# Four-layer attention kernel: causal term in row groups of 32, bias row and residual added by VectorE, key mask carried beside the maxima, new order of work

## What was changed

- Causal term (layer 1): one matmul over 128 partitions for each of four stacks becomes two rounds of four matmuls over 32 partitions each, every one in its own row group; `one_part` and `causal_part` hold the two halves of identity and mask, copied to all four row groups by VectorE in the set-up.
- Key mask (layer 3) in the transposed scores: its matmul falls away. The mask stands as one further row in `spread_pen` (row 0 of a group), against a row of ones in the split maxima, whose rows move by one; VectorE makes `spread_pen` once a turn. The mask matmul of the other scores stays.
- Layer 2 score bias: the matmul of one row falls away; `s2_bias` holds it on all partitions, and VectorE adds it while it moves the scores out of PSUM into prob2, which maxima and exponentials then read.
- Layer 3 residual: the matmuls with the identity become transposes into the second half of the region, and VectorE adds them and b_out in an operation of its own.
- All four ORDER tables and ROOMY are new. In the loop, f3_1 moves to the next pass, xnT_0, fold_k_0 and y1T_0 from the end of a pass to the start of the next.

```diff
     "loop": {
-        "tensor": ("fold_k_1 y1T_1 xnT_1 h1_0 s0_0 f1_0 s0_1 s2_0 h1_1 fold_v_1 fold_v_0 p2T_0 f1_1 ctx1 o2_0 s2_1 p0T_0 p2T_1 "
-                   "s3_0 o0_0 o2_1 p0T_1 max3_0 s3_1 o0_1 st3_0 max3_1 q1_0 st3_1 pv3_0 s1_0 pv3_1 q1_1 at3_0 at3_1 s1_1 a3T_0 "
-                   "max1_0 w3_0 a3T_1 st1_0 max1_1 w3_1 st1_1 pv1_0 ctx3 pv1_1 y3T_0 y3T_1 at1_0 ctxT+ h3_0 at1_1 h3_1 xnT_0+ f3_0 "
-                   "f3_1 fold_k_0+ y1T_0+"),
-        "vector": ("stats4- y1T_0 fold_k_0 fold_k_1 y1T_1 squares xnT_1 s0_00 s0_01 f1_0 s0_10 s2_0 s0_11 rsum2_0 sums0_0 f1_1 "
-                   "ctx1 s2_1 o2_0 rsum2_1 sums0_1 s3_0 o2_1 mask s3_1 o0_0 o0_1 max3_1 s1_0 at3_0 at3_1 s1_1 w3_0 max1_1 w3_1 "
-                   "stats3 ctx3 y3T_0 at1_0 y3T_1 at1_1 stats1 xnT_0+ f3_1 f3_0"),
...
+        "tensor": ("xnT_0 fold_k_0 y1T_0 fold_k_1 y1T_1 h1_0 xnT_1 s0_0 f1_0 s0_1 s2_0 f3_1- h1_1 fold_v_0 fold_v_1 p2T_0 f1_1 "
+                   "ctx1 s2_1 o2_0 p0T_0 p2T_1 s3_0 o2_1 o0_0 p0T_1 max3_0 s3_1 o0_1 st3_0 max3_1 q1_0 st3_1 pv3_0 s1_0 pv3_1 "
+                   "at3_0 q1_1 at3_1 max1_0 s1_1 a3T_1 a3T_0 w3_1 st1_0 w3_0 max1_1 st1_1 ctx3 pv1_0 pv1_1 y3T_0 y3T_1 at1_0 ctxT+ "
+                   "h3_0 at1_1 h3_1 f3_0"),
+        "vector": ("squares y1T_0 fold_k_0 fold_k_1 xnT_1 y1T_1 s0_00 s0_01 f1_0 s0_10 s2_0 s0_11 rsum2_0 sums0_0 f1_1 ctx1 s2_1 "
+                   "f3_1- o2_0 rsum2_1 sums0_1 s3_0 o2_1 stats4- s3_1 mask o0_0 o0_1 max3_1 s1_0 at3_0 at3_1 s1_1 w3_1 w3_0 stats3 "
+                   "ctx3 y3T_0 at1_0 y3T_1 at1_1 stats1 f3_0 xnT_0+"),
...
     },
...
-    "loop": ("at3_0 ctxT f1_0 f1_1 f3_0 f3_1 o0_1 pv1_0 pv1_1 q1_1 s2_1 xnT_0 y3T_0 y3T_1").split(),
+    "loop": ("ctx1 ctxT f1_1 f3_0 max1_0 o0_1 pv1_0 pv1_1 q1_1 s2_1 xnT_0 y3T_0 y3T_1").split(),
...
         ident = sb("ident", [P, P])
-        ident_bf = sb("ident_bf", [P, P], bf16)
-        ones_row = sb("ones_row", [1, P])
+        one_part = sb("one_part", [P, 2, P], bf16)
         rep_id = probT["3"][0:DH, 0, 7, 0:D].rearrange("p (h d) -> p h d", d=DH)
         head_of = sb("head_of", [P, HEADS])
         stack_head = sb("stack_head", [P, STACKS])
-        spread = sb("spread", [P, HEADS, KL], f32r)
-        causal = sb("causal", [P, 2, KL], bf16)
+        spread, spread_pen = sb("spread", [P, STACKS, KL], f32r), sb("spread_pen", [P, G, STACKS, KL], f32r)
+        at_first = sb("at_first", [P, 1])
+        causal_part = sb("causal_part", [P, 2, 2, KL], bf16)
...
-                               pattern=[[-1, P]], channel_multiplier=1)
+            for n in range(2):
+                pool.affine_select(out=one_part[:, n, :], in_=one_part[:, n, :], compare_op=ALU.not_equal, fill=1.0, base=n * GROUP,
+                                   pattern=[[-1, P]], channel_multiplier=1)
+                pool.affine_select(out=causal_part[:, n, :, :], in_=causal_part[:, n, :, :], compare_op=ALU.is_ge, fill=CAUSAL_FILL,
+                                   base=n * GROUP, pattern=[[0, 2], [-1, KL]], channel_multiplier=1)
             pool.affine_select(out=rep_id[:, :, :], in_=rep_id[:, :, :], compare_op=ALU.not_equal, fill=1.0, base=0,
...
                     ps, free, b = opened(("ctx_k3", 0, 0))
                     if turn > 0:
                         dve.wait_ge(k_blocks_ready["3"], turn * G)
-                    dve.tensor_scalar(pen[:, :, :, :], m01[:, :].rearrange("p (g k) -> p g k", k=KL).unsqueeze(2).broadcast_to([P, G, 2, KL]),
-                                      1.0, -MASK_FILL, ALU.subtract, ALU.mult)
+                    link(dve.tensor_scalar(pen[:, :, :], m01[:, :].rearrange("p (g k) -> p g k", k=KL),
+                                           1.0, -MASK_FILL, ALU.subtract, ALU.mult))
                     dve.tensor_tensor(out=kT["3"][:, :], in0=ps[:, 0:D], in1=m01[:, :], op=ALU.mult).then_inc(kT_ready["3"], 1)
+
+                    for g in SEQS:
+                        dve.scalar_tensor_tensor(out=spread_pen[:, g, :, :], in0=pen[:, g, :].unsqueeze(1).broadcast_to([P, STACKS, KL]),
+                                                 scalar=at_first[:, 0:1], in1=spread[:, :, :].bitcast(f32), op0=ALU.mult, op1=ALU.add)
                     dve.tensor_scalar(fold2[:, :], ps[:, D:2 * D], c2[:, 0:1], None, ALU.add)
-                    dve.tensor_scalar(s2_row[:, :], ps[0:1, 2 * D:3 * D], c2[0:1, 2:3], None, ALU.add).then_inc(free, 1)
+                    dve.tensor_scalar(s2_bias[:, :], ps[:, 2 * D:3 * D], c2[:, 2:3], None, ALU.add).then_inc(free, 1)
...
-            setup(dve.tensor_copy(spread[:, :, :], spread_f))
+            spread_sum = junk[:, 0:2, :].rearrange("p a n -> p (a n)").rearrange("p (a k) -> p a k", k=KL)
+            setup(dve.reduce_sum(spread_sum, spread_f.rearrange("p (s a) k -> p a k s", a=4), axis=AX.X))
+            setup(dve.tensor_copy(spread[:, :, :], spread_sum))
+            for s in range(1, STACKS):
+                dve.tensor_copy(one_part[s * GROUP:(s + 1) * GROUP, :, :], one_part[0:GROUP, :, :])
+                dve.tensor_copy(causal_part[s * GROUP:(s + 1) * GROUP, :, :, :], causal_part[0:GROUP, :, :, :])
             for s in range(STACKS):
                 dve.memset(first_row[s * GROUP:s * GROUP + 1, :], 1.0)
+                dve.memset(at_first[s * GROUP:s * GROUP + 1, :], 1.0)
...
-                    hi, lo = (nmax_hl[l][:, g, :, :, 4 * n:4 * n + 4] for n in range(2))
+                    hi, lo = (nmax_hl[l][:, g, :, :, 4 * n + 1:4 * n + 5] for n in range(2))
...
                 def maxima2(g):
-                    ps, _, b = opened(("s2", g, 0))
-                    dve.tensor_reduce(out=nmax2[:, g, :], in_=ps[:, 0:TILES * KL].rearrange("p (t k) -> p t k", k=KL),
+                    ps, free, b = opened(("s2", g, 0))
+                    dve.tensor_tensor(out=prob2[:, g, :, :], in0=ps[:, 0:TILES * KL].rearrange("p (t k) -> p t k", k=KL),
+                                      in1=s2_bias[:, g * KL:(g + 1) * KL].unsqueeze(1).broadcast_to([P, TILES, KL]),
+                                      op=ALU.add).then_inc(free, 1)
+                    dve.wait_ge(free, b.is_drained())
+                    dve.tensor_reduce(out=nmax2[:, g, :], in_=prob2[:, g, :, :],
                                       op=ALU.max, axis=AX.X, negate=True).then_inc(nmax2_ready, 1)
 
                 def normalise2(g):
-                    b = burst("s2", g, 0)
...
                 def out3(g):
                     ps, free, b = opened(("w3", g, 0))
-                    dve.tensor_tensor(out=pre["3"][:, g, :, :], in0=tiles_of(ps), in1=row("b_out").unsqueeze(1).broadcast_to([P, TILES, D]),
+                    link(dve.tensor_tensor(out=pre["3"][:, g, :, :], in0=ps[:, QL:2 * QL].rearrange("p (t n) -> p t n", n=D),
+                                           in1=row("b_out").unsqueeze(1).broadcast_to([P, TILES, D]), op=ALU.add))
+                    dve.tensor_tensor(out=pre["3"][:, g, :, :], in0=tiles_of(ps), in1=pre["3"][:, g, :, :],
                                       op=ALU.add).then_inc(free, 1)
                     dve.wait_ge(free, b.is_drained())
...
                     for t in TS:
-                        rows_of = slice(t * P, (t + 1) * P)
-                        mm(ps[:, t * D:(t + 1) * D], qT["3"][:, g, rows_of], ident[:, :], start=True, stop=False)
-                        last = mm(ps[:, t * D:(t + 1) * D], xT["3"][:, g, rows_of], w_out[:, :], start=False, stop=True)
+                        nc.tensor.transpose(ps[:, QL + t * P:QL + (t + 1) * P], qT["3"][:, g, t * P:(t + 1) * P], ident[:, :])
+                    for t in TS:
+                        last = mm(ps[:, t * D:(t + 1) * D], xT["3"][:, g, t * P:(t + 1) * P], w_out[:, :], start=True, stop=True)
                     last.then_inc(full, 1)
...
-                    mm(ps[0:1, 2 * D:3 * D], c2[:, 1:2], ctxT[:, :], start=True, stop=True).then_inc(full, 1)
+                    mm(ps[:, 2 * D:3 * D], c2[:, 1:2].broadcast_to([P, P]), ctxT[:, :], start=True, stop=True).then_inc(full, 1)
...
                     ready(("q1" if l == "1" else "o2", g, 0))
                     pe.wait_ge(k_blocks_ready[l], i * G + g + 1)
                     banks, full = open_banks("s" + l, g)
+                    for n in range(2 if l == "1" else 0):
+                        for s in range(STACKS):
+                            mm(banks[s][:, 0:QL], one_part[group(s), n, :], causal_part[group(s), n, 0, :].unsqueeze(1).broadcast_to([GROUP, 4, KL]),
+                               start=(n == 0), stop=False, skip_group_check=True)
                     for s in range(STACKS):
-                        if l == "1":
-
-                            mm(banks[s][:, 0:QL], ident_bf[:, :], causal[:, 0, :].unsqueeze(1).broadcast_to([P, 4, KL]),
-                               start=True, stop=False, skip_group_check=True)
-                        else:
-                            mm(banks[s], first_row[group(s), :], pen[group(s), g, 0, :].unsqueeze(1).broadcast_to([GROUP, 8, KL]),
```

(72 more changed lines are left out.)

## What the kernel has to compute

```python
# layer 0: RMS norm, 16 heads of 64, residual
x = x + softmax(split(rms(x)*norm_w @ wq) @ split(ctx @ wk).T) @ split(ctx @ wv) @ wo
# layer 1: 16 heads of 8, causal, residual, layer norm, gelu MLP
s = (x @ Wq.T + bq) @ (ctx @ Wk.T + bk).T / 8**0.5        # per head
s = where(tril(ones(256, 64)), s, -1e9)
y = layernorm(softmax(s) @ (ctx @ Wv.T + bv) + x) * ln_g + ln_b
x = gelu(y @ W1.T + b1) @ W2.T + b2 + y
# layer 2: one head of 128, residual
x = softmax((x @ Wq.T + bq) @ (ctx @ Wk.T + bk).T) @ (ctx @ Wv.T + bv) + x
# layer 3: 16 heads of 8 (8x8 weights), key mask, layer norm, relu MLP, layer norm
s = where(mask == 0, -1e20, q @ k.T) / 128**0.5            # per head
y = layernorm(softmax(s) @ v @ w_out + b_out + x) * g1 + beta1
out = layernorm(relu(y @ w_ff1 + b_ff1) @ w_ff2 + b_ff2 + y) * g2 + beta2
```

## Where the time went without the edit

| what | value |
|---|---|
| time, median of 3 | 627.93 us |
| profiled execution, its own time | 627.52 us |
| its span | 625.7 us |
| PE busy | 575.8 us, 92% |
| PEld busy | 447.0 us, 71% |
| DVE busy | 429.2 us, 69% |
| ACT busy | 375.1 us, 60% |
| POOL busy | 147.0 us, 23% |
| chain that ended last | PE 77%, DVE 11%, ACT 7%, issue 4%, POOL 2% |
| mean granted TensorE clock | 0.979 |

### One profiled run, no edit

One profiled execution on the slowest core, in us unless ns is written; L12 is line 12 of the kernel. 1 busy time (PEld: TensorE's weight loads), 2 busy tenths in 40 slices (PEclk: granted clock), 3 DMA queues, 4 the chain that ended last, 5 costly groups with the idle time before them and its releaser, 6 DMA issues.

```text
span 625.7 us, 12794 instructions
## 1 busy us (share of the span) xinstructions
PE 575.8 (92%) x4994; PEld 447.0 (71%) x4994; DVE 429.2 (69%) x988; ACT 375.1 (60%) x713; POOL 147.0 (23%) x162
## 2 busy tenths in 40 slices
PE   4978899999999999999999999999999999998755
PEld 4756676769686877769686877769686877767535
DVE  2595479577975689577975689477975689474533
ACT  2552477457864687557854787557854777557143
POOL 4030102203031322313131322313131323212013
PEclk9989899999999999999999999999999999999798
DMA  7400000000001000100001000100001000000001
GB/s 227 90 0 2 1 2 1 27 2 1 1 3 43 1 1 2 43 2 2 0 2 43 1 2 1 43 2 2 1 2 43 2 1 2 18 2 1 0 1 35
DMA packets 18347, 10.21 MB, mean 16 GB/s; under 512 B 3440, under 2 KB 17648, under 8 KB 18288
## 3 DMA queue, kind: packets, MB, share of 16 engines
q1 hardware_dynamic: 18288, 9.39, 5.7%
HBM read 7.28 MB, written 2.10 MB: 15 GB/s over the span
## 4 chain that ended last, share of the span: by engine, by line
PE 77%; DVE 11%; ACT 7%; issue 4%; POOL 2%; POOLq 0%; DVEq 0%
PE ps_big L1205 10%; PE ps_small L1237 5%; PE ps_big L1268 5%; PE ps_big L1228 5%; PE ps_big L1286 5%; PE ps_big L1172 4%; PE ps_big L1237 4%; PE ps_big L1189 4%; PE ps_big L1348 4%; DVE nmax L802 4%; ACT probT L602 3%; PE ps_big L1301 3%; PE ps_big L1340 3%; DVE early L817 2%; PE ps_small L1061 2%
## 5 line engine op out<-in xcount | busy, mean ns | idle before, releaser
L802 DVE TENSOR_REDUCE nmax<-ps_big 128x16 f32<-128x1024 f32 x96 | 114.2, 1217 | 57.5 <-PE ps_big L1268 53.3
L602 ACT ACTIVATE probT<-ps_big 128x1024 f32<-128x1024 f32 x64 | 62.0, 1021 | 53.1 <-PE ps_big L1290 53.1
L507 POOL TENSOR_TENSOR rstd<-var,half_power 128x4 f32<-128x4 f32 (+1 forms) x26 | 25.1, 966 | 242.2 <-DVE var L862 242.2
L499 POOL TENSOR_TENSOR early<-early,rsum 128x1024 f32<-128x1024 f32 x16 | 44.0, 2752 | 144.7 <-DVE rsum L838 144.7
L613 ACT ACTIVATE hT<-ps_big,cols 128x256 f32<-128x256 f32 x128 | 49.9, 476 | 14.3 <-PE ps_big L1205 14.1
L557 ACT ACTIVATE probT<-ps_big 128x1024 f32<-128x1024 f32 x32 | 31.9, 1020 | 43.4 <-PE ps_big L1228 43.0
L630 ACT ACTIVATE pre<-pre,shift,rstd 128x128 f32<-128x128 f32 x92 | 37.8, 483 | 11.3 <-POOL shift L508 11.3
L1205 PE MATMUL ps_big<-y_hi,up_hi 128*128 128x256 f32 x128 | 39.2, 307 | 0.8 <-DVE y_lo L897 0.8
L817 DVE TENSOR_TENSOR early<-ps_big,nmax 128x1024 f32<-128x1024 f32 x32 | 39.2, 1224 | 1.1
L587 ACT ACTIVATE early<-early,rs 128x1024 f32<-128x1024 f32 x32 | 36.5, 1149 | 4.4 <-DVE early L817 4.2
L837 DVE TENSOR_REDUCE sums<-early 128x16 f32<-128x1024 f32 x32 | 37.9, 1186 | 0.0
(11 more groups left out here) (268 smaller groups left out, 1361.9 us busy)
## 6 DMA issues: line engine op xcount, KB each, us to landing
x_in<-x SPq DMA_DIRECT2D x8, 256.0 KB, 3.5
out<-pre SPq DMA_DIRECT2D x7, 256.0 KB, 2.5
early<-L_xattn_wk SPq DMA_DIRECT2D x1, 512.0 KB, 3.7
early<-L_xattn_wq SPq DMA_DIRECT2D x1, 512.0 KB, 4.5
early<-L_xattn_wv SPq DMA_DIRECT2D x1, 512.0 KB, 6.5
early<-L_xattn_wo SPq DMA_DIRECT2D x1, 512.0 KB, 7.8
c_in<-ctx SPq DMA_DIRECT2D x8, 64.0 KB, 2.3
m_in<-mask_Bx1x1xS_if SPq DMA_DIRECT2D x8, 64.0 KB, 3.4
```

What stands on the lines that cost most here:

```text
L499: pool.tensor_tensor(out=prob[:, g, 1, :].rearrange("p (h k) -> p h k", k=KL), in0=prob[:, g, 1, :].rearrange("p (h k) -> p h k", k=KL), i ...
L602: act.activation(probT[l][:, g, 4 * half:4 * half + 4, :], psum[b.region][:, :].rearrange("p (c q) -> p c q", q=QL), ACT.Exp, scale=scale) ...
L802: return dve.tensor_reduce(out=nmax[l][:, g, part * HEADS:(part + 1) * HEADS], in_=ps[:, :].rearrange("p (h k) -> p h k", k=KL), op=ALU.ma ...
```

## A guess before measuring

TensorE was taken to set the pace, busy 74.16 of 76.00 us a turn. Of about 24 us removed, 85% (20 us) less 3.5 given back leaves 16.5 us saved: 611 us predicted, range 601 to 621.

## On the chip

Run time went down by 1.1%.

The change took the time from 627.55 us to 620.52 us (medians of 17 runs each); the ratio is 0.9889, with a 95% interval of 0.9866 to 0.9912. Ratios leave out runs over 1.5% above the fastest of the same kernel, two of the 17 after. The kernel became faster by 1.1%, less than half of what was forecast. The profiled execution took 620.41 us.

What follows compares the result with a forecast made beforehand.

Steps and rivals of the forecast that it cites:

- What was removed from TensorE: TensorE matmuls: bias rows 7.8 us, residual 8.4, mask 5, causal term 3; about 24 us removed in sum.
- the residual's transposes: Layer 3 residual: 32 transposes at 0.13 us, about 4.5 us, replace identity matmuls of 12.9 us, saving 8.4.
- the causal term: Layer 1 causal matmuls in row groups: only 3 us credited of 15.8, as instructions double.
- the mask: Mask matmul of the transposed scores: worth 6.6 us, counted as 5 because the next matmuls must start the accumulation.
- 85% of it reaches the end, since TensorE is busy 74 of 76 us: Loop: TensorE sets the pace, so 85% of the 24 us removed, 20 us, shortens the kernel.
- VectorE's 20 us fit in, 2.5 us a turn: VectorE's additions and mask spread: some 20 us in all, raising a turn to 59.5 of about 73 us, which fits.
- The prediction's way to a slower end: Additions and new order hold back PSUM regions and probabilities: TensorE waits 4 us more in seven passes, near 640 us; slower by over 1%: 0.05.
- 3 to 4 us given back in the first and the last pass: First and last pass: bias and residual additions and longer set-up lie on the path, costing 3 to 4 us.

## Review

### Why the prediction was wrong: the removed work was counted right, its share that reaches the end was not

**The main cause of the measured outcome: most of the time taken from TensorE became waiting for VectorE and ScalarE.** In the six whole turns of the loop TensorE was busy 20.35 us less (410.07 to 389.72), and they became only 8.35 us shorter (420.75 to 412.40). Its idle time in a turn rose from 1.78 to 3.78 us. How much reaches the end depends on operations and order together, as the runs below show; which chain of the other engines sets the turn is read from the waits and not shown by a run.

**What was removed from TensorE: right in size.** Some 24 us were forecast; by the groups of the trace that were changed it is 25.4 us. The mis-sized terms offset each other: the residual's transposes saved 6.2 us, not 8.4 (0.21 us each in their place, not the 0.13 of a long run of transposes), the causal term 4.8 us, not 3, and the mask 6.6, not 5. With the order kept, the new operations took 15.3 us off TensorE's busy time in six turns (410.07 to 394.81), some 20 us for eight turns. The new order, with every operation as before, took another 4.0 off (410.07 to 406.09), though it removes no work; so not all of the fall in busy time is work removed.

**"85% of it reaches the end, since TensorE is busy 74 of 76 us": this step failed.** TensorE was busy 25.7 us less in the whole kernel and the span 7.1 us shorter; its idle time rose from 49.9 to 68.5 us. A turn became 1.39 us shorter for 3.39 us less TensorE time, and the loop with the step into it gained 10.1 us (494.0 to 483.9 us), where the forecast had 20. The 76 us of the prediction were more than a turn, which took 70.13 us with TensorE busy 68.35; the share, 97%, is the same, so this slip is not what failed. A TensorE that is 97% busy showed that it was the tightest chain, not that the next one was far off. Another lay close behind: VectorE's maxima (1.22 us for a region), ScalarE's exponentials (1.02 us) and the splits, copies and normalisations between them, in the stretch from which most of the work was taken. In that stretch 2.11 us less TensorE time made the turn 0.94 us shorter.

**Operations and order act together.** The time of the seven turns (from the first to the last transpose of the first attention's probabilities), by profiled execution:

| | old order | new order |
|---|---|---|
| old operations | 494.0 us | 497.9 us |
| new operations | 494.7 us | 483.9 us |
| new operations, VectorE's additions left out | 483.7 us | 482.6 us |

With the new operations in the old order the kernel took 632.78 us, slower than before (ratio 1.0059, 1.0031 to 1.0087), though the removed work was gone from TensorE: VectorE's additions stood ahead of the release of a PSUM region that the transposes of layer 1's maxima wait for, and cost 11.0 us of the loop (494.7 against 483.7 with them left out; 6.7 of them with the residual addition alone left out). The new order takes the additions out of TensorE's way: leaving them out there moved the time from 620.52 to 619.99 us. It has waits of its own, which the old operations show just as well in it (632.13 us): 4.2 us in six turns for the normalised tiles of layer 3, 2.9 for the transposed maxima of layer 1, 2.6 for their split and 2.4 for ScalarE's exponentials, where the kernel after has 4.5, 2.9, 2.6 and 2.4.

So the answer to where the rest went has three parts, the first two measured by changing one thing:

- In the old order all of the loop's gain is taken by VectorE's added work: 11.0 us.
- The new order gives it back: the loop is 10.8 us shorter by it (494.7 to 483.9).
- Even with no additions the loop gains only 10.3 us in the old order and 11.4 in the new, for some 18.6 and 23.3 us less TensorE busy time in seven turns (seven sixths of 15.93 and 19.95): about half, not 85%. The rest shows as waits for ScalarE's exponentials and for VectorE's drains, and in the new order without additions TensorE holds 65% of the chain that ended last, against 77% before. That these chains set the turn is read from the waits; no run shortened an exponential or a maximum, so this part is argued, not shown.

**"VectorE's 20 us fit in, 2.5 us a turn": right in the end, and wrong about why.** The additions made VectorE busy 16.5 us more, and it is busy 71% after. In the old order, at the same load (449.2 us, 71%), the same additions cost 11.0 us. The load said nothing of it; the place in the queue did. The prediction's way to a slower end, additions that hold back PSUM regions, is what the old order shows, and its price there of some 11 us was less than the 28 us given.

**"3 to 4 us given back in the first and the last pass": right in the sum, by luck.** The start is 6.1 us longer and the tail 3.1 us shorter, 3.0 us net; part of the tail is the clock, granted at 0.93 from 580 to 600 us where it was 0.74 before. Of the start 3.3 us are the longer set-up (a reduction of 1.93 us where VectorE's copy took 0.69, six copies between row groups, and 0.6 us of GpSimd's) ahead of the one copy that the weight fold waits for: with the new operations in the old order and the additions left out, at a granted clock of 1.00 from 20 to 40 us, the start was 43.7 us, just these 3.3 us more than before. With that copy moved ahead of the set-up in the new order, the start was 3.0 us shorter. The remaining 2.8 us are the new order and a lower granted clock (0.91 from 20 to 40 us). The new order under the old operations had 1.0 us, at 0.91 too, so no run separates the two.

### What to carry to other kernels

Time taken from the busiest engine is worth its full price only until the next chain is reached: before counting it, look in the stretch that it comes from at how much slack the other engines' chain has there, not at the share of busy time. When work moves from TensorE to an engine that drains PSUM, find what that engine's next operation in its queue releases: the addition of the residual, some 0.44 us, fourteen times in seven turns, cost 6.7 us of the loop in one order, about its full length; in the other, all additions together cost 1.3 us. Operations and order have to be tried together: the new operations alone took 632.78 us and the new order alone 632.13, where the kernel before took some 628 and both together took 620.52.

### What the runs showed of the hardware that was not expected

**A VectorE operation of 0.19 us took 1.14 us beside GpSimd.** In the kernel before, one of the four small subtractions of a turn ended only when GpSimd's addition did (258.39 + 1.14 = 259.53, against 258.20 + 1.28 = 259.48). Timeline of the kernel before:

```profile
258.17 0.18 DVE L809 CAST nmax_hl<-nmax 128x32 fp32r<-128x32 f32 x1
258.20 1.28 POOL L517 TENSOR_TENSOR pre<-pre,bc 128x512 f32<-128x512 f32 x1
258.39 1.14 DVE L810 TENSOR_TENSOR nmax_hl<-nmax,nmax_hl 128x32 fp32r<-128x32 f32 x1
```

The mean of that group was 372 ns in the kernel before, 343 ns with the new operations in the old order, and 192 and 196 ns with the new order, under the old operations and the new: 5.6 us of VectorE's time in all. That the new order puts GpSimd's additions elsewhere is the likely reason, not a tested one. A reduction out of PSUM at 256.93 us ran beside another GpSimd addition in its usual 1.21 us. The Trainium skill ("SBUF — State Buffer", Who interferes with whom) has VectorE and GpSimd share a second pair of ports under an exclusive lock; the row agrees with it. No run here was made to test it.

**The clock is granted unevenly in the sparse parts of the same code.** In the loop it was 1.00 in the windows shown. From 580 to 600 us, where TensorE waits for others, it was 0.74 in the kernel before, 0.93 in the kernel after and 0.67 in the kernel after with only the copy of the query weights moved ahead of the set-up, whose code for the tail is the same: means of a stretch in which the clock was in part at the lower of its two levels, 1.2 and 2.4 GHz. The tails of these last two differ by 5.6 us (93.8 against 88.2), with no difference in their code. From 30 to 33 us of the kernel after the granted clock was 0.50, the lower level, and matmuls of 128x512 began every 0.43 us there, against every 0.23 at 1.00. Differences of a few microseconds are therefore read from the trace stage by stage, not from one time.
